# Attention keys: four of six row blocks by DMA and two copied on VectorE, the rows of ones set by GpSimd, six slots of key parts

## The chip, the cores and the metric

One Trainium2 chip, one launch on its 8 cores. Every core runs the same program on its own 256 of the 2048 queries (every eighth one) and on all 2048 keys; the cores do not talk to each other. The metric is the device time of the slowest core in microseconds (us). A second clock is used for places in the program: us from the start of the span of the profiled core.

## The reference, cut to what matters

```python
x = x + attn(layernorm(x))       # x: 1 x 2048 x 256, 16 heads of 16, causal
    Q = (X @ Wq.T + bq) * scale;  K = (X @ Wk.T + bk) * scale;  V = X @ Wv.T + bv
    scores = einsum('bqhd,bkhd->bhqk', Q, K)         # masked above the diagonal
    out = softmax(scores) @ V;  return out @ Wo.T + bo
x = x + ffn(layernorm(x))        # 8 experts 256 x 256, the best 2 of each row by a router
```

The scores must be close to float32, since `Wq` and `Wk` are drawn eight times larger than usual. A head has 16 dimensions only, so a plain score matmul would use 16 of TensorE's 128 rows.

## The kernel before

**Scores in parts.** Queries and keys are each cut into three bf16 parts (high, middle, low), whose sum is the float32 value. Of the nine products of a query part with a key part, six are kept; they are stacked along the contraction, 6 x 16 = 96 rows (`TERMS`, `SR`), so that one bf16 matmul gives a float32 score. `Qo` holds the query parts and `Ko` the key parts in that layout, one row for each (dimension, term) pair. Rows 96 to 98 (`SR` to `SX`) of `Ko` are ones, and the same rows of `Qo` get minus the row maximum, cut in three parts too, so that the score matmul subtracts the maximum by itself.

**How the layout is made.** For each of four chunks `c` of 512 keys and each half `f` of the features (eight heads), TensorE makes the keys ("K"), ScalarE writes their high part ("cut", `split_high`), VectorE the rest (`split_rest`, L842), ScalarE the middle part ("mid", L703) and VectorE or, for the first chunk, GpSimd the low part (L850, L989). These three lie in one of `K_SLOTS` slots of `parts_k`; `split_high` of the fifth and later items waits until the store out of its slot has landed. The SyncE queue (SP) stores the parts to a scratch in HBM, `k_parts` (L433, two stores of 384 KB a chunk), and reads them back into rows of `Ko` ("gather", L421): six DMAs a chunk, 256 KB each, one for each term. The queries go the same way (`q_parts`, L413, six DMAs of 128 KB). `place_ones` (L405) fills rows 96 to 98 of `Ko` for all chunks by three DMAs, each of which reads one row of 512 ones and writes it 64 times into one row of `Ko`.

**What sets the order.** `schedule()` writes out one list of items, `ORDER`; each engine runs through it and does its own share in that order. SP's share: store chunk 0, store the queries, gather chunk 0, gather the queries, store chunk 1, ones, gather chunk 1, stores of chunks 2 and 3, gather chunk 2, the small late inputs, gather chunk 3, the expert weights (`xT<-in_We`, L455). One DMA queue carries them all.

**Two passes.** For a group `g` of four heads and a block `b` of 32 queries the items "M" compute scores against a chunk `c` of keys (PE L521 into one of three banks `MB`) and VectorE takes their row maximum (L889, or L894 where the causal edge lies in the block). The first M of a chunk waits for its gather (`k_ops[c]`). Once a group's maxima are folded, GpSimd cuts them in three (L998 to L1001), TensorE turns them ("turn", L532), ScalarE puts them into `Qo` (L711). Then come 48 units: "S" n computes two tiles of transposed scores (PE L618), ScalarE takes the exponential, GpSimd clears what lies above the diagonal in the 32 units that touch it (L1007, L1008), and "PV" n, three units later, multiplies by the values (PE L639). The first 16 units are query block 0; its M items of chunks 0 and 1 come before or among them. The M items of query block 1 (chunks 0 to 3) are spread among units 6 to 35. The values "V" (PE L504) of chunks 2 and 3 lie among the first M items. The router and experts end the program.

## Time and profile before

| | |
|---|---|
| time of three executions, us | 166.43, 161.66, 163.09 (median 163.09) |
| the profiled execution, us | 161.17 |
| its span on the slowest core (core 0), us | 159.4 |
| spans of all cores, us | 156.2 to 159.4 |
| busy share of the span | PE 88%, VectorE 62%, ScalarE 43%, GpSimd 34% |
| chain that ended last | PE 52%, DMA 15%, VectorE 10%, SP's queue 7%, issue 7% |
| DMA | 17.42 MB, mean 109 GB/s, nearly all before 84 us |

The profiled execution took 1.8 us more than its span: that is what lies around the program. Busy shares are means over stages that differ: the chain of the work that ended last, and what each engine waited for, tell which stage is bound by what.

### The profile page before, as it was taken

The page shows a single profiled execution, that of the slowest core. Times are in us where ns is not written, and L with a number is a line of the kernel's source. Part 1 is how long each engine was busy: PE and PEld are TensorE (multiplying, and loading weights), DVE is VectorE, ACT ScalarE, POOL GpSimd, SP SyncE. Part 2 cuts the span into 40 slices and gives each one's busy share as a digit, 9 for nine tenths or more (in the row PEclk, how much of TensorE's full clock was granted, in tenths as well). Part 3 has the DMA queues.
Part 4 walks back from the last instruction along what each step waited for, and adds up shares of the span by engine and source line. Part 5 has one row for each costly group of instructions (what it writes and reads, how often), then busy time and mean ns, then how long its engine had stood idle before and what let it go on. Part 6 is the DMA issues. An engine that isn't in the chain of part 4 may idle for free.

```text
span 159.4 us, 4464 instructions; the slowest of 8 cores (156.2 to 159.4 us)
## 1 busy us (share of the span) xinstructions
PE 139.5 (88%) x1788; PEld 90.7 (57%) x1788; DVE 99.5 (62%) x297; ACT 69.1 (43%) x142; POOL 53.4 (34%) x126
## 2 busy tenths in 40 slices
PE   7949998999649399796699899998998999989993
PEld 2334763765316155464455566756665787768871
DVE  0675899673174416776265898999789312156892
ACT  3051674663150012766132657647656877300100
POOL 8612565000000001688253751830640551801000
PEclk9996999999975859999656999999999999999998
DMA  4699337999989999999980000000000000000100
GB/s 140 136 243 261 108 138 160 228 232 275 98 74 228 272 221 223 216 244 226 270 264 8 0 4 4 0 4 4 0 4 0 6 4 6 0 0 0 37 0 33
DMA packets 13253, 17.42 MB, mean 109 GB/s; under 512 B 2184, under 2 KB 12240, under 8 KB 12368
## 3 DMA queue, kind: packets, MB, share of 16 engines
q1 hardware_dynamic: 13232, 17.13, 45.3%
q8 instruction: 14, 0.23, 0.6%
q14 instruction: 7, 0.06, 0.1%
HBM read 13.13 MB, written 3.80 MB: 106 GB/s over the span
## 4 chain that ended last, share of the span: by engine, by line
PE 52%; DMA 15%; DVE 10%; SPq 7%; issue 7%; ACT 5%; POOL 2%; DVEq 0%; ACTq 0%
PE OB L639 12%; PE ST L618 9%; PE MB L521 8%; DMA k_parts<-parts_k 8%; PE ST L573 7%; DMA Ko<-k_parts 5%; SPq L421 4%; PE ST L504 3%; DVE pm L889 3%; PE MB L545 2%; SPq L413 2%; DMA x_sb<-in_X 2%; PE ST L495 2%; PE OB L573 2%; PE MB L540 1%
## 5 line engine op out<-in xcount | busy, mean ns | idle before, releaser
L889 DVE TENSOR_REDUCE pm<-MB 128x1 f32<-128x512 f32 x48 | 31.5, 686 | 11.1 <-PE MB L521 10.6
L521 PE MATMUL MB<-Ko,Qo 96*32 96x512 bf16 (+1 forms) x320 | 29.0, 405 | 9.7 <-DVE pm L894 3.8
L741 ACT ACTIVATE x_sb<-ST 128x512 f32<-128x512 f32 (+3 forms) x64 | 22.6, 410 | 19.8 <-PE ST L618 18.8
L639 PE MATMUL OB<-x_sb,Vg 128*32 128x128 f32 (+7 forms) x768 | 25.7, 255 | 0.3 <-ACT O_sb L731 0.3
L618 PEld LDWEIGHTS ST<-Qo,Ko 99*128 99x128 bf16 x384 | 20.4, 102 | 9.4 <-issue 7.2
L618 PE MATMUL ST<-Qo,Ko 99*128 99x128 bf16 (+7 forms) x384 | 25.2, 208 | 0.0
L894 DVE CUSTOM_DVE_ANT_0 junk<-MB,tri 128x256 bf16<-128x256 f32 (+1 forms) x32 | 17.3, 553 | 9.8 <-PE MB L521 9.8
L1007 POOL TENSOR_SCALAR x_sb<-x_sb 128x128 f32<-128x128 f32 x32 | 16.8, 524 | 14.2 <-ACT x_sb L741 14.2
L744 ACT ACTIVATE x_sb<-ST 128x1024 f32<-128x1024 f32 x16 | 16.2, 1023 | 9.1 <-PE ST L618 9.1
L998 POOL CAST mparts<-mr 128x4 bf16<-128x4 f32 x8 | 1.5, 194 | 53.2 <-DVE mr L856 53.1
L639 PEld LDWEIGHTS OB<-x_sb,Vg 128*32 128x32 f32 x768 | 16.2, 113 | 4.1 <-issue 0.9
L504 PE MATMUL ST<-wv,xT 128*128 128x256 f32 x64 | 18.5, 439 | 0.0
L521 PEld LDWEIGHTS MB<-Ko,Qo 96*32 96x32 bf16 x320 | 8.7, 102 | 15.8 <-issue 8.2
L495 PE MATMUL ST<-xT,wk 128*128 128x512 f32 x32 | 16.0, 642 | 0.8 <-ACT xT L684 0.8
L504 PEld LDWEIGHTS ST<-wv,xT 128*128 128x128 f32 x64 | 13.4, 218 | 3.8 <-issue 1.7
L1008 POOL TENSOR_TENSOR x_sb<-x_sb,edge 128x128 f32<-128x128 f32 x32 | 14.6, 456 | 2.7
L573 PE MATMUL ST<-xT 128*128 128x256 f32 x48 | 12.0, 387 | 0.0
L842 DVE SCALAR_TENSOR_TENSOR rest<-ST,bqk,parts_k 128x512 f32<-128x512 f32 x8 | 5.9, 747 | 8.9 <-ACT parts_k L695 8.9
L982 POOL TENSOR_TENSOR rs<-ve,neg_half 128x4 f32<-128x4 f32 (+2 forms) x7 | 5.9, 843 | 16.5 <-DVE ve L795 16.4
L684 ACT ACTIVATE Vg<-ST 128x512 f32<-128x512 f32 x8 | 4.8, 594 | 14.3 <-PE ST L504 14.2
L695 ACT ACTIVATE parts_k<-ST,bqk 128x512 bf16<-128x512 f32 x8 | 5.5, 686 | 11.2 <-DMA k_parts<-parts_k 6.2
L495 PEld LDWEIGHTS ST<-xT,wk 128*128 128x128 f32 x32 | 6.2, 203 | 7.1 <-issue 5.5
(99 smaller groups left out, 155.8 us busy)
## 6 DMA issues: line engine op xcount, KB each, us to landing
Ko<-k_parts SPq DMA_DIRECT2D x24, 256.0 KB, 6.0
k_parts<-parts_k SPq DMA_DIRECT2D x8, 384.0 KB, 8.4
xT<-in_We SPq DMA_DIRECT2D x8, 256.0 KB, 9.0
x_sb<-in_X SPq DMA_DIRECT2D x3, 512.0 KB, 9.5
Qo<-q_parts SPq DMA_DIRECT2D x6, 128.0 KB, 6.2
x_sb<-in_X SPq DMA_DIRECT2D x2, 256.0 KB, 3.2
q_parts<-parts_q SPq DMA_DIRECT2D x2, 192.0 KB, 4.1
xq<-in_Xq SPq DMA_DIRECT2D x1, 256.0 KB, 5.9
```

The source lines that it names most:

```text
L495: last = nc.tensor.matmul(bank, wk[:, a, P * f:P * (f + 1)], xT[:, a, CW * c:CW * (c + 1)], start=(a == 0), stop=(a == FC - 1))
L504: last = nc.tensor.matmul(bank[:, D * t:D * (t + 1)], xT[:, a, row:row + P], wv[:, a, :], start=(a == 0), stop=(a == FC - 1))
L521: last = nc.tensor.matmul(bank[BQ * j:BQ * (j + 1), 0:w], Qo[0:SR, (HG * g + j) % HF, f, BQ * b:BQ * (b + 1)], Ko[0:SR, c, HG * g + j, 0:w ...
L573: last = nc.tensor.matmul(bank[:, 0:F], xT2[:, qb, a, :], we_sb[:, a, F * e:F * (e + 1)], start=(a == 0), stop=(a == FC - 1))
L618: last = nc.tensor.matmul(ST[n % 2][:, k, j, 0:P - q0], Ko[0:SX, (kt + k) // TC, h, row:row + P], Qo[0:SX, h % HF, h // HF, P * qb + q0:P ...
L639: last = nc.tensor.matmul(OB[VW * j:VW * (j + 1), q0:P], Vg[:, kt + k, slot_of(g, j), :], probs[:, n % P_SLOTS, k, j, 0:P - q0], start=(kt ...
L741: last = nc.scalar.activation(probs[:, n % P_SLOTS, k, :, 0:w], ST[n % 2][:, k, :, 0:w], ACT.Exp, scale=SCALE)
L744: last = nc.scalar.activation(probs[:, n % P_SLOTS, :, :, :], ST[n % 2][:, :, :, :], ACT.Exp, scale=SCALE)
L889: nc.vector.tensor_reduce(first, bank[:, 0:w], AX.X, ALU.max).then_inc(read_dve, 1)
L894: nc.vector.tensor_tensor_reduce(out=junk[:, k % M_RING, 0:w], in0=bank[:, 0:w], in1=tri[:, CW - w:CW], scale=1.0, scalar=NEG, op0=ALU.add ...
L1007: link(nc.gpsimd.tensor_scalar(block_, block_, BIG, None, ALU.min))
L1008: nc.gpsimd.tensor_tensor(block_, block_, edge[:, :, :], ALU.mult).then_inc(mask_done, 1)
```

## The change

Seven edits, which belong together.

1. `Ko` gets another order of rows. Rows 0 to 31 hold high and middle key parts in turn, rows 32 to 63 hold the same again, rows 64 to 95 low and high parts in turn. `Qo`'s rows are placed to match, so that the same six products are summed. The queries still take six DMAs.
2. A gather of keys now issues four DMAs: two for rows 0 to 31 (semaphore `k_pair[c]`), two for rows 64 to 95 (`k_rest[c]`).
3. VectorE copies rows 0 to 31 to rows 32 to 63 (`double(c)`), one copy for each half of the heads, 32 partitions x 4096 bf16 each, two a chunk, eight in all. The first waits for `k_pair[c]`.
4. The first M of a chunk and half now waits for `k_rest[c]` and for that half's copy (`doubled`).
5. GpSimd sets the ones in `Ko` itself, by four memsets (3 partitions x 4096 float32, whose bits are two bf16 ones each), after the last normalisation of X; each waits for the one before. The three DMAs and the tile `ones` are gone.
6. `parts_k` has six slots, not four, so `split_high` of chunk 3 waits for the stores of chunk 0 and not of chunk 1.
7. The copies stand in `ORDER` as `("double", c)`: for chunk 0 before the keys of chunk 3, for chunk 1 ahead of `far[0]`, for chunk 2 at unit 5 and for chunk 3 at unit 10.

```diff
@@ -58,8 +58,12 @@
-PAIRS = [(q, k) for q in range(PARTS) for k in range(PARTS - q)]
-TERMS = len(PAIRS)
+Q_ROWS = [(0, 0), (1, 0), (32, 1), (33, 1), (64, 0), (65, 2)]
+K_PAIR = [(0, 0), (1, 1)]
+K_REST = [(64, 2), (65, 0)]
+TERMS = len(Q_ROWS)
+PAIR = 2 * DH
+ONE_TWICE = 1.0019378662109375
...
-K_SLOTS = 4
+K_SLOTS = 6
...
-    order += transposes(3) + [("ones",), ("gather", 1)] + middles(2) + values_of(1)[1:] + keys(3) + cuts(3)
+    order += transposes(3) + [("ones",), ("gather", 1)] + middles(2) + values_of(1)[1:] + [("double", 0)] + keys(3) + cuts(3)
...
-    order += [first] + near[:3] + middles(3) + [("gather", 2), ("late",), ("gather", 3)] + near[3:6] + [second] + near[6:]
+    order += [first] + near[:3] + middles(3) + [("gather", 2), ("late",), ("gather", 3)] + near[3:6] + [second] + near[6:] + [("double", 1)]
...
+    at[5].append(("double", 2))
+    at[10].insert(0, ("double", 3))
...
-                for n, (_, part) in enumerate(PAIRS):
-                    sp.dma_start(Ko[n:SR:TERMS, c, :, :].rearrange("p (f h) w -> p f (h w)", f=FC),
-                                 k_d[c, :, part].rearrange("f d n -> d f n")).then_inc(k_ops[c], 16)
+                for rows, landed in ((K_PAIR, k_pair[c]), (K_REST, k_rest[c])):
+                    for row, part in rows:
+                        sp.dma_start(Ko[row:row + PAIR:2, c, :, :].rearrange("p (f h) w -> p f (h w)", f=FC),
+                                     k_d[c, :, part].rearrange("f d n -> d f n")).then_inc(landed, 16)
...
-                    if item == FIRST_OF_KEYS[c]:
-
-                        pe.wait_ge(k_ops[c], 16 * TERMS)
+                    if item == FIRST_OF_KEYS[c, f]:
+
+                        pe.wait_ge(k_rest[c], 16 * len(K_REST))
+                        pe.wait_ge(doubled, FC * c + f + 1)
...
+            def double(c):
+
+                dve.wait_ge(k_pair[c], 16 * len(K_PAIR))
+                for f in range(FC):
+                    heads = slice(HF * f, HF * (f + 1))
+                    nc.vector.tensor_copy(Ko[PAIR:2 * PAIR, c, heads, :], Ko[0:PAIR, c, heads, :]).then_inc(doubled, 1)
...
+                elif item[0] == "ones":
+                    pool.wait_ge(normed, CHUNK_JOBS[NC - 1] + 1)
+                    for c in range(NC):
+                        nc.gpsimd.memset(Ko[SR:SX, c, :, :].rearrange("p h w -> p (h w)").bitcast(F32), ONE_TWICE)\
+                            .then_inc(ones_placed, 1)
+                        pool.wait_ge(ones_placed, c + 1)
```

On VectorE, before, the stretch from the last normalisation to the first maxima reads as follows (L842 is `split_rest`, first of chunk 2, then of chunk 3; L850 the low parts of chunk 2; L965 the cast of the identity; L894 the maximum of an M item at the edge).

```order
L820 TENSOR_SCALAR x_sb<-x_sb,mv,ta 128x256 x4
L842 SCALAR_TENSOR_TENSOR rest<-ST,bqk,parts_k 128x512 x2
L850 TENSOR_TENSOR parts_k<-rest,parts_k 128x512 x2
L842 SCALAR_TENSOR_TENSOR rest<-ST,bqk,parts_k 128x512 x2
L965 CAST id_b<-id_f 128x128
L894 ISA junk,pm<-MB,tri 128x256
```

The same stretch of VectorE in the changed kernel:

```order
L820 TENSOR_SCALAR x_sb<-x_sb,mv,ta 128x256 x4
L842 SCALAR_TENSOR_TENSOR rest<-ST,bqk,parts_k 128x512 x2
L850 TENSOR_TENSOR parts_k<-rest,parts_k 128x512 x2
L954 COPY Ko<-Ko 32x4096 x2
L842 SCALAR_TENSOR_TENSOR rest<-ST,bqk,parts_k 128x512 x2
L974 CAST id_b<-id_f 128x128
```

The two copies of chunk 0 stand ahead of `split_rest` of chunk 3, and so ahead of every maximum.

On GpSimd, in the changed kernel, from the last `rsqrt` (L991) to the first maxima that it cuts in three (L1007), with the semaphores that each row waits for:

```order
L991 TENSOR_TENSOR rs<-ve,neg_half 128x4 [waits var_ready] x2
L1034 MEMSET Ko 3x4096 [waits normed]
L1034 MEMSET Ko 3x4096 [waits ones_placed] x3
L1007 CAST mparts<-mr 128x4 [waits folded,ones_placed]
L1008 TENSOR_TENSOR mx<-mr,mparts 128x4 [waits pool_step]
```

Before, nothing stood between the first and the fourth of these rows. The memsets start when VectorE has ended the last normalisation (L820, the first row of the fences above), and so run beside the L842, L850 and L954 rows of VectorE.

## Rows read from the trace of the kernel before

**Rows 1.** The page: clock granted to TensorE in 40 slices of 3.98 us, in tenths.
```profile
PEclk9996999999975859999656999999999999999998
```

**Rows 2.** Who waited for whom: waiter, releaser, us in total, times, longest.
```profile
ACT parts_k L695 <- DMA k_parts<-parts_k: 6.2, 2, 4.2
...
PE MB L521 <- DVE pm L894: 3.8, 1, 3.8
...
PE MB L521 <- DMA Ko<-k_parts: 2.6, 1, 2.6
```

**Rows 3.** Timeline of SP's queue: start, length, line, what, how many, in us.
```profile
26.51 3.88 SPq L421 DMA_DIRECT2D Ko<-k_parts  x6
...
34.22 1.76 SPq L433 DMA_DIRECT2D k_parts<-parts_k  x2
36.02 4.01 SPq L405 DMA_DIRECT2D Ko<-ones  x3
```

**Rows 4.** Chain that ended last, 35 to 62 us: start, length, what, in us.
```profile
35.49 8.55 DMA k_parts<-parts_k
...
47.30 7.78 DMA Ko<-k_parts
...
55.21 0.29 PE MB L521 x4
```

**Rows 5.** Busy us by stretch: length, PE, PEld, DVE, ACT, POOL, clock, DMA share, GB/s.
```profile
34.00:38.00 4.00, 4.00 (x21) 3.04 (x20) 2.05 (x3) 3.20 (x6) 0.00 (x0) 1.00 0.99 225
...
42.00:44.00 2.00, 0.35 (x12) 0.00 (x0) 0.75 (x1) 0.12 (x1) 0.00 (x0) 1.00 0.80 28
```

**Rows 6.** Timeline of ScalarE, VectorE and TensorE, 36 to 64 us.
```profile
36.29 1.29 DVE L850 TENSOR_TENSOR parts_k<-rest,parts_k 128x512 bf16<-128x512 f32 x2 [0.74 <-ACT parts_k L703]
...
41.73 0.62 PE L521 MATMUL MB<-Ko,Qo 96*32 96x256 bf16 x12
...
44.85 0.75 DVE L842 SCALAR_TENSOR_TENSOR rest<-ST,bqk,parts_k 128x512 f32<-128x512 f32 x1 [1.94 <-ACT parts_k L695]
...
45.65 0.42 DVE L894 CUSTOM_DVE_ANT_0 junk<-MB,tri 128x256 bf16<-128x256 f32 x1
...
52.23 0.69 DVE L894 CUSTOM_DVE_ANT_0 junk<-MB,tri 128x512 bf16<-128x512 f32 x1
...
63.33 0.59 PE L618 MATMUL ST<-Qo,Ko 99*128 99x128 bf16 x8
```

**Rows 7.** DMA to landing of the first four key gathers (26.0 to 28.6 us), min/median/max.
```profile
DMA to landing us min/median/max: 4.2/4.7/5.4
```

**Rows 8.** Groups by line and form: count, busy us, mean ns of one.
```profile
L889 DVE TENSOR_REDUCE pm<-MB 128x1 f32<-128x512 f32 x48 | 31.5, 686 | 11.1 <-PE MB L521 10.6
L1013 POOL MEMSET Vg<- 128x4096 f32 x1 | 3.5, 3507 | 0.0
L827 DVE MEMSET zeros<- 128x256 uint32 x1 | 0.3, 272 | 0.8 <-PEq L1080 0.8
```

**Rows 9.** L820 of VectorE, durations in ns (min/median/max), 17 to 20 us.
```profile
L820 DVE TENSOR_SCALAR x_sb<-x_sb,mv,ta x4: 402/411/1272, 17.7 to 19.6; 128x256 f32<-128x256 f32 x4
```

**Rows 10.** Timeline of GpSimd at 18 us; VectorE and GpSimd at 135 us.
```profile
18.35 1.16 POOL L989 TENSOR_TENSOR parts_k<-rest,parts_k 128x512 bf16<-128x512 f32 x1 [1.09 <-ACT parts_k L703]
...
135.02 0.53 POOL L1007 TENSOR_SCALAR x_sb<-x_sb 128x128 f32<-128x128 f32 x1 [4.88 <-ACT x_sb L741]
...
135.06 0.29 DVE L913 COPY rec_wide<-rec 128x64 f32<-128x64 f32 x1
```

**Rows 11.** Busy us by stretch in the units (columns as in rows 5).
```profile
63.30:74.50 11.20, 9.79 (x238) 6.62 (x234) 8.57 (x23) 7.29 (x21) 8.56 (x26) 1.00 0.98 224
74.50:87.00 12.50, 10.09 (x143) 5.83 (x135) 6.08 (x13) 4.07 (x12) 5.31 (x12) 0.59 0.69 192
```

**Rows 12.** Timeline of TensorE at 77 us; last L820 of VectorE at 33 us.
```profile
32.89 0.40 DVE L820 TENSOR_SCALAR x_sb<-x_sb,mv,ta 128x256 f32<-128x256 f32 x1
...
77.20 0.61 PE L521 MATMUL MB<-Ko,Qo 96*32 96x512 bf16 x2 [2.42 <-issue]
```

More of the change, by code:

```diff
@@ L220 @@
 FIRST_M = [i for i in DVE_ITEMS if i[0] == "M"][0]
-FIRST_OF_KEYS = [[i for i in DVE_ITEMS if i[0] == "M" and i[3] == c][0] for c in range(NC)]
+FIRST_OF_KEYS = {(c, f): [i for i in DVE_ITEMS if i[0] == "M" and i[3] == c and HG * i[1] // HF == f][0]
+                 for c in range(NC) for f in range(FC)}
 def build_program(nc, X, Xq, WqT, WkT, WvT, WoT, bq, bk, bv, bo, Wr, We, be, ident, sumsel, trimask, edgemask, out):
@@ L254, in build_program @@
         iota = sb("iota", [P, E])
-        ones = sb("ones", [PARTS, CW], BF16)
         zeros = sb("zeros", [P, CW], BF16)
@@ L315, in build_program @@
             sem(n) for n in ("masks_loaded", "bo_loaded", "late_loaded", "we_loaded"))
-        consts_ready, pool_consts, v_frame, zeros_ready, ones_ready, ones_placed = (
-            sem(n) for n in ("consts_ready", "pool_consts", "v_frame", "zeros_ready", "ones_ready", "ones_placed"))
+        consts_ready, pool_consts, v_frame, zeros_ready, ones_placed = (
+            sem(n) for n in ("consts_ready", "pool_consts", "v_frame", "zeros_ready", "ones_placed"))
         dve_step, pool_step = sem("dve_step"), sem("pool_step")
@@ L325, in build_program @@
         q_ops = sem("q_ops")
-        k_ops = [sem(f"k_ops{c}") for c in range(NC)]
+        k_pair, k_rest = ([sem(f"{n}{c}") for c in range(NC)] for n in ("k_pair", "k_rest"))
+        doubled = sem("doubled")
         stream_ready, read_dve, read_act = sem("stream_ready"), sem("read_dve"), sem("read_act")
@@ L399, in _ @@
             sp.dma_start(edge[:, :, :], edgemask).then_inc(masks_loaded, 16)
-            def place_ones():
-                sp.wait_ge(ones_ready, 1)
-                for row in range(PARTS):
-                    sp.dma_start(Ko[SR + row:SR + row + 1, :, :, :].rearrange("p c h w -> p (c h) w"),
-                                 ones[row:row + 1, :].unsqueeze(1).broadcast_to([1, NC * H, CW])).then_inc(ones_placed, 16)
             def gather_queries():
@@ L411, in gather_queries @@
                     sp.wait_ge(stored[SPLITS.index(("Q", f))], 16)
-                for n, (part, _) in enumerate(PAIRS):
-                    sp.dma_start(Qo[n:SR:TERMS, :, :, :].rearrange("p j f q -> p (j f q)"),
+                for row, part in Q_ROWS:
+                    sp.dma_start(Qo[row:row + PAIR:2, :, :, :].rearrange("p j f q -> p (j f q)"),
                                  q_d[part].rearrange("d j f q -> d (j f q)")).then_inc(q_ops, 16)
@@ L437, in _ @@
                     store(split_item(item))
-                elif item[0] == "ones":
-                    place_ones()
                 elif item[0] == "gather queries":
@@ L607, in scores @@
                 if n == 0:
-                    pe.wait_ge(ones_placed, 16 * PARTS)
+                    pe.wait_ge(ones_placed, NC)
                     for before in PRO[-4:]:
@@ L947, in stream @@
                     dve.wait_ge(read_dve, DVE_ITEMS.index(item) + 1)
+            def double(c):
[3 more added lines that the diff above has]
+                    nc.vector.tensor_copy(Ko[PAIR:2 * PAIR, c, heads, :], Ko[0:PAIR, c, heads, :]).then_inc(doubled, 1)
             for item in ORDER:
-                if item[0] == "moments":
+                if item[0] == "double":
+                    double(item[1])
+                elif item[0] == "moments":
                     tiles, _, loaded = jobs[item[1]]
@@ L1010, in _ @@
             link(nc.gpsimd.memset(neg_half[:, :], -0.5))
-            nc.gpsimd.memset(ones[:, :], 1.0).then_inc(ones_ready, 1)
             frame = Vg[:, :, :, :].rearrange("p t h v -> p (t h v)").rearrange("p (n v) -> p n v", v=2 * VW)
```

## Prediction, made before the changed kernel was run

> **What bounds the kernel now.** I read the waits first, then followed the two that concern keys through the chain of waits, the timeline and the busy time by stretch. The span is 159.4 us, the execution 161.2, so 1.8 us lie around it; my sum starts from 161.2 and compares with that. The 161.2 are 1% under the median of the three runs (163.1), and the three differ by more.
>
> Two idle times of TensorE lie ahead of the units: 3.8 us in which the maxima wait for VectorE, and 2.6 us in which they wait for a gather of keys [rows 2]. The first: twelve matmuls fill the three banks at 41.73, but VectorE reads the first bank at 45.65 only, because it has `split_rest` of chunk 3 to do first, whose second half runs at 44.85 behind ScalarE [rows 6]. ScalarE waited for the stores of chunk 1 to leave their slots, 6.2 us in two waits [rows 2]. The second of those stores was issued at 35.49 and took 8.55 us, until 44.04 [rows 4]. So that one landing holds the slot, and also the gather of chunk 1, which starts behind it, whose last DMA takes 7.78 us and releases TensorE at 55.21 [rows 4]. The units start 8.1 us later, at 63.33 [rows 6].
>
> Why did the store take 8.55 us? SP issued it late: six gathers stand ahead of it, 3.88 us for six, 0.65 each [rows 3]. And the queue was slow: it moves 225 GB/s from 34 to 38 us, and 28 GB/s from 42 to 44 us while its engines are 80% busy [rows 5]. What lies in it then are the three DMAs of ones, issued from 36.02 [rows 3]: 192 KB, all written into three rows. They make the queue busy and nearly empty of bytes.
>
> From 63.33 on TensorE is the busiest engine: 9.79 of 11.2 us up to 74.5, then 10.09 of 12.5 at 0.59 of the clock [rows 11], with a hole of 2.42 us at 77.2 that no engine ends [rows 12]; its clock is full again from slice 22 on (87.7 us) [rows 1]. So a gain ahead of the units should reach the end.
>
> **The change, part by part.**
>
> *Fewer DMAs.* Ahead of the stores of chunk 1 SP issues two fewer, 2 x 0.65 = 1.3 us, and 512 KB fewer lie in the queue, 512/225 = 2.3 us. The ones are gone. The first four gathers took 4.2 to 5.4 us from issue to landing [rows 7]. The second store, issued at 35.49 - 1.3 = 34.2, lands at 41 if it finds the backlog shorter by 2.3 us and no ones behind it (6.8 us). At best it takes the 5.4 us of [rows 7] and lands at 39.6; at worst the ones cost it nothing and it lands at 44.04 - 2.3 = 41.7. I take 41: 3 us earlier.
>
> *Four gathers of chunk 1.* From 41, four issues of 0.65 put the last at 43; with up to 5.4 us to land that is 48.4. Before, the sixth landed at 55.08 [rows 4].
>
> *Six slots.* Chunk 3's high parts wait for nothing. That takes the 6.2 us of ScalarE away [rows 2]. VectorE would do `split_rest` of chunk 3 right behind the low parts of chunk 2, which end at 37.58 [rows 6].
>
> *The copies.* The trace has no bf16 copy in SBUF. At the reduce's rate (512 elements in 686 ns) 4096 elements take at most 5.5 us. By bytes at the rate of the zeros' memset (1 KB in 272 ns) 8 KB take 2.2 us, and 1.1 if half of the 272 ns are a fixed cost, which a short op can't tell [rows 8]. A dense 16-bit copy is nearest to that memset; I take 1.2 us and keep 1.1 to 5.5. So a chunk costs VectorE 2.4 us. The Trainium skill (VectorE: DVE Perf Modes, "Side-by-side: where the cycles go for N=2048 bf16") has four elements a cycle for such a copy; by its figures 4096 elements make an estimate of 1.2 us, and the sum would be the same.
>
> Undisturbed, chunk 0's two copies run from 37.6 to 40.0 and `split_rest` of chunk 3 (2 x 0.75 [rows 6]) to 41.6, when the first bank is full anyway (41.73). The first maximum moves from 45.65 to 41.9. From the first to the eighth maximum VectorE needs at most 7.2 us (45.65 to 52.92 [rows 6]), of which about 2 are TensorE at half clock; I take 5.2 to 7.2. So chunk 1's first copy starts at 47.1 to 49.1 and ends 1.2 later, about when the last gather lands. TensorE goes on at 48.4 to 50.3, not 55.2: 4.9 to 6.8 us earlier.
>
> *The ones on GpSimd.* Four memsets of 4096 float32 at 3.5 us [rows 8] are 14 us. They start when the last normalisation ends (32.89 + 0.40 [rows 12]) and end near 47.5, well ahead of the first unit that needs them (56 or later). If the copies wait, then for these. GpSimd has nothing else there: its busy time is 0 in [rows 5]. The copy of chunk 0 arrives at 37.6, in the second memset (36.9 to 40.4). VectorE does wait for GpSimd in this trace: one of four L820 takes 1272 ns where the median is 411 [rows 9], and that while L989 of GpSimd runs (18.35, 1.16 us); but a copy that starts 0.04 us into L1007 takes 0.29 us and ends before it does [rows 10]. So the price of a memset for a copy lies between nothing and the rest of the memset, 2.8 us, for the first copy. If that is lost once, the first maximum comes at 44.7 instead of 41.9, chunk 1's first copy ends at 51.1 to 53.1, and TensorE goes on 2.1 to 4.1 us earlier than now. Between the middles of waiting once (3.1) and of not waiting (5.9) I take **4.5 us earlier** at the gate of chunk 1. A page of rules speaks against the change here: the Trainium skill (SBUF — State Buffer, "Who interferes with whom") says that VectorE in a two-port mode and GpSimd lock each other out for a whole instruction. The L820 row agrees, the L913 row does not.
>
> *From the gate to the units* TensorE needs 8.1 us, and one slice of that (55.8 to 59.8) has half the clock, behind the wait for the gather [rows 1]. With a shorter wait up to 2.0 us of it come back, or nothing; I take 0.5.
>
> *Copies of chunks 2 and 3* fall in the units. VectorE has 8.57 of 11.2 us busy up to 74.5, and 6.08 of 12.5 from there to 87; GpSimd 8.56 of 11.2 in the first [rows 11]. 2.4 us fit into the 2.6 us that VectorE has left there, but not at the right moments: with three banks, TensorE waits whenever VectorE is 2 us late. I take +1.0 us for both, between 0 (the hole at 77.2 hides it) and 2.4 (all of chunk 2's copies, with chunk 3's hidden). Gathers 2 and 3 get earlier with the rest and are not waited for now.
>
> **Sum.** 161.2 - 4.5 - 0.5 + 1.0 = **157.2 us**; with the ends, 161.2 - 6.8 - 2.0 = 152.4 and 161.2 - 2.1 + 2.4 = 161.5.
>
> **Rivals.**
> *GpSimd gets in between the two copies of chunk 0* (the other sign). If a memset that waits is served before the next copy, as L989 got in between two L820 [rows 9, 10], then: first copy 40.4 to 41.6, third memset to 45.1, second copy to 46.3, `split_rest` to 47.8. The first maximum is at 47.8, 2.1 us later than before; with 7.2 us to the eighth and 1.2 for the first copy of chunk 1, TensorE goes on at 56.2, 1.0 us later. Sum 161.2 + 1.0 + 1.0 = 163.2 us. It decides once the copies' waits together pass 3.9 us (55.2 less the 50.3 of the slower undisturbed case and the 1.0 of the units); here they are 5.9. For it: the full lock of the L820 row, in which GpSimd came first by 0.03 us. Against it: the L913 row. By the same rule of the Trainium skill this is what would happen, since the one that issues first gets the ports.
>
> *Copies at one element at a time*, 5.5 us: chunk 0's two end at 48.6, the first maximum is at 50.1, chunk 1's first copy ends at 62.8, 7.6 us late, and in the units 22 us of copies meet 9.0 idle us of VectorE (2.6 and 6.4) [rows 11]: 13 more at worst, half of it taken, 175 us. For it only that the trace has no such copy.
>
> *The units take the gain back*: TensorE comes to the hole at 77.2 with the expert weights still in the queue, and GpSimd, 76% busy up to 74.5, is held off by the copies of chunk 2. Then 2 to 3 of the 5 us go: 160 us. The other way round, if the hole closes and the clock of slices 19 to 21 (0.6, 0.5, 0.6) [rows 1] stays up, half of the 5 us lost there may come back: 154 us.
>
> **How the numbers follow.** Forecast 0.50 (153 to 159, since its middle is 157.2), gain taken back 0.12 (160), GpSimd in between 0.30 (163.2), slow copies 0.04 (175), more than the forecast 0.04 (154 and less). From 153 to 164 lie some 0.85. Over 2% means beyond 158.0 or 164.4 from 161.2, about what a measurement of this kernel can tell from no change. Faster by that: most of the forecast and what lies below it, 0.50. Slower: the slow copies and a part of the third case, 0.14. Within: 0.36.
>
> **What would show each step.** The second store of chunk 1 lands near 41 and no stretch at 28 GB/s is left; L695 of ScalarE waits for no DMA; each L954 takes 1.2 us where GpSimd rests. Decisive is the second L954: if it starts near 38.8 or 41.6 and takes 1.2 us the forecast stands, if it ends near 46 the rival does. The first L894 should start at 42 to 44.5, the first row of L618 (then with a new line number) near 58.3. The forecast is wrong if the time from that row to the end, 96.1 us now, grows by more than 2 us.

## The result, and the profile after

| | before | changed |
|---|---|---|
| median of four executions, us | 163.42 (161.66 to 166.43) | 170.64 (169.40 to 182.05) |
| ratio changed to before | | 1.041, 95% interval 1.025 to 1.057 |
| the profiled execution, us | 161.17 | 169.67 |
| spans of the eight cores, us | 156.2 to 159.4 | 161.8 to 167.6 |

The changed kernel is slower by 4.1%. The forecast was 157.2 us, with a range of 153 to 164: it missed in sign and in range. Some executions of these kernels were disturbed, with cores of one die slower at a granted clock of 0.82 or less (0.85 and more in the others): the means of spans below leave them out, and a ratio, which uses only executions near the kernel's fastest, is given where enough of those were left.

The page of the changed kernel is of core 1 (before: core 0). Its line of the granted clock answers to [rows 1]; the groups of L1034 and L954 are the two operations that the change brought.

```profile
span 167.6 us, 4467 instructions; the slowest of 8 cores (161.8 to 167.6 us)
PE   7979798997048697997998999999999999998993
PEclk9999999999956789555555559999999999999999
PE 56%; DVE 23%; issue 8%; DMA 5%; ACT 3%; SPq 2%; POOL 2%; DVEq 0%; POOLq 0%
L1034 POOL MEMSET Ko<- 3x4096 f32 x4 | 16.0, 3992 | 6.7 <-DVE x_sb L820 6.5
L954 DVE COPY Ko<-Ko 32x4096 bf16<-32x4096 bf16 x8 | 15.6, 1983 | 0.1
```

Four things are in it. DMA fell from 15% to 5% of the chain and VectorE rose from 10% to 23%. TensorE is idle in slice 11 and mostly in slice 12 (42 to 50 us). A memset of three partitions takes as long as one of 128 (3507 ns in [rows 8]) or longer. And TensorE's clock, full again from 87.7 us on before, is at half here in eight slices in a row, to some 100 us.

Who waited for whom, core 1 of the changed kernel (columns as in [rows 2]):

```profile
PEld MB L521 <- DVE pm L894: 7.9, 2, 7.7
PE MB L521 <- DVE pm L894: 7.3, 1, 7.3
ACT parts_k L703 <- DVE rest L842: 6.6, 2, 4.4
POOL Ko L1034 <- DVE x_sb L820: 6.5, 1, 6.5
PE MB L521 <- DVE Ko L954: 2.1, 1, 2.1
```

Both waits for DMA of [rows 2] are gone. In their place the wait for VectorE grew from 3.8 to 7.3 us, and 2.1 us are a wait for a copy. The timeline of VectorE and GpSimd says why (core 1, columns as in [rows 6]):

```profile
31.88 16.14 POOL L1034 MEMSET Ko<- 3x4096 f32 x4 [6.51 <-DVE x_sb L820]
...
34.82 1.29 DVE L850 TENSOR_TENSOR parts_k<-rest,parts_k 128x512 bf16<-128x512 f32 x2 [0.74 <-ACT parts_k L703]
36.14 8.42 DVE L954 COPY Ko<-Ko 32x4096 bf16<-32x4096 bf16 x2
44.60 1.41 DVE L842 SCALAR_TENSOR_TENSOR rest<-ST,bqk,parts_k 128x512 f32<-128x512 f32 x2
...
45.92 2.18 DVE L974 CAST id_b<-id_f 128x128 bf16<-128x128 f32 x1
46.05 2.05 DVE L894 CUSTOM_DVE_ANT_0 junk<-MB,tri 128x256 bf16<-128x256 f32 x1
...
48.19 1.26 PE L521 MATMUL MB<-Ko,Qo 96*32 96x512 bf16 x12 [7.31 <-DVE pm L894]
...
54.40 2.35 DVE L954 COPY Ko<-Ko 32x4096 bf16<-32x4096 bf16 x2
55.76 0.29 PE L521 MATMUL MB<-Ko,Qo 96*32 96x256 bf16 x4 [2.06 <-DVE Ko L954]
```

The two copies of chunk 0 take 8.42 us (3.89 and 4.61); the two of chunk 1 take 2.35. The difference is GpSimd's memsets, which run from 31.88 to 48.02. The first two take 3.51 us each and the last two 4.48, longer by most of a copy: memset and copy are served in turn, each waiting for the other's end. The cast of `id_b`, a 0.22 us operation before, takes 2.18 and ends with the fourth memset (48.10 and 48.02), and the three maxima behind it, recorded with 2.05, 1.71 and 1.10 us, end only then. `split_rest` (L842) and the low parts (L850) keep their 0.75 and 0.69 us each beside a memset. On all eight cores the copies of chunk 0 took 3.88 to 3.89 and 4.61 us. The gather of chunk 1, for whose sake the change is made, landed at 45.2 on this core; TensorE could start on it at 55.76 only, after 2.06 us of waiting for VectorE's first copy.

The DMA queue did get better. The stretches of [rows 5] on core 1 of the changed kernel:

```profile
34.00:38.00 4.00, 4.00 (x13) 2.21 (x12) 3.23 (x4) 2.49 (x5) 3.94 (x2) 1.00 0.63 203
...
42.00:44.00 2.00, 0.00 (x0) 0.00 (x0) 2.00 (x1) 0.00 (x0) 1.94 (x2) 1.00 0.91 198
```

The stretch at 28 GB/s is gone: the slowest of the four from 34 to 48 us moves 168.

The second loss is in the units. It is read best on a core whose clock is still full when the copies of chunk 2 come, core 3 (copies, their neighbours on GpSimd and TensorE):

```profile
70.91 2.49 DVE L954 COPY Ko<-Ko 32x4096 bf16<-32x4096 bf16 x2
...
71.06 2.48 POOL L1016 TENSOR_SCALAR x_sb<-x_sb 128x128 f32<-128x128 f32 x1
...
73.43 1.29 DVE L889 TENSOR_REDUCE pm<-MB 128x1 f32<-128x512 f32 x2
...
74.17 0.40 PE L521 MATMUL MB<-Ko,Qo 96*32 96x512 bf16 x4 [1.57 <-DVE pm L889]
...
75.14 1.03 ACT L741 ACTIVATE x_sb<-ST 128x512 f32<-128x512 f32 x2 [3.26 <-PE ST L618]
```

And the same core by stretch (columns as in [rows 5]):

```profile
68.00:73.00 5.00, 4.25 (x114) 2.67 (x112) 4.17 (x9) 3.50 (x10) 4.61 (x10) 1.00 0.64 205
73.00:78.00 5.00, 3.83 (x50) 2.67 (x50) 3.89 (x10) 1.62 (x3) 4.44 (x12) 0.70 0.01 3
78.00:83.00 5.00, 5.00 (x86) 2.84 (x83) 4.04 (x8) 1.99 (x7) 3.22 (x4) 0.50 0.00 2
83.00:88.00 5.00, 4.42 (x55) 2.49 (x48) 3.79 (x10) 1.03 (x2) 2.40 (x6) 0.50 0.01 3
88.00:93.00 5.00, 4.93 (x85) 3.12 (x86) 3.26 (x12) 2.36 (x8) 2.88 (x9) 0.50 0.00 0
93.00:98.00 5.00, 5.00 (x91) 3.02 (x84) 3.30 (x9) 1.98 (x4) 2.20 (x3) 0.75 0.01 3
```

For 2.49 us VectorE reads no bank, all three banks `MB` stay full, and TensorE, which takes its items in order, has nothing to do from 72.6 to 74.17. GpSimd's masking, 0.52 us by itself, is held for 2.48 and so the "PV" behind it too. The wait itself costs 1.6 us. But the clock fell to its lower level (1.2 GHz) at 75.0, and came back only at 95.5. A fall at this place is nothing new: before, TensorE of the same core idled for 2.68 us and its clock was at half from 76.2 to 86.4 (timeline of TensorE, core 3 of the kernel before):

```profile
76.97 0.61 PE L521 MATMUL MB<-Ko,Qo 96*32 96x512 bf16 x2 [2.68 <-issue]
```

What is new is how long it lasts, 20.5 us and not 10.2.

### The profile page after: what moved, and what is told of

Its sections match the earlier page's. It is cut to its first block, busy times and chain, and to the rows that moved or that the text cites. A ratio compares the mean times of both kernels' runs of the same rounds, so it can differ in the third digit from the quotient of the medians.

```text
span 167.6 us, 4467 instructions; the slowest of 8 cores (161.8 to 167.6 us)
## 1 busy us (share of the span) xinstructions
PE 146.3 (87%) x1788; PEld 95.0 (57%) x1788; DVE 115.1 (69%) x305; ACT 69.8 (42%) x142; POOL 73.1 (44%) x129
## 4 chain that ended last, share of the span: by engine, by line
PE 56%; DVE 23%; issue 8%; DMA 5%; ACT 3%; SPq 2%; POOL 2%; DVEq 0%; POOLq 0%
PE OB L639 12%; PE ST L618 10%; PE MB L521 9%; PE ST L573 7%; PE ST L503 5%; DMA x_sb<-in_X 5%; DVE Ko L954 5%; DVE pm L889 4%; DVE st L790 3%; PE ST L494 2%; PE MB L545 2%; DVE x_sb L820 2%; DVE rest L842 2%; PE OB L573 2%; PE MB L540 2%
## 5 line engine op out<-in xcount | busy, mean ns | idle before, releaser
L521 PE MATMUL MB<-Ko,Qo 96*32 96x512 bf16 (+1 forms) x320 | 32.1, 441 | 11.5 <-DVE pm L894 7.3
L618 PEld LDWEIGHTS ST<-Qo,Ko 99*128 99x128 bf16 x384 | 22.5, 109 | 11.9 <-issue 6.9
L639 PE MATMUL OB<-x_sb,Vg 128*32 128x128 f32 (+7 forms) x768 | 28.2, 274 | 0.0
L618 PE MATMUL ST<-Qo,Ko 99*128 99x128 bf16 (+7 forms) x384 | 27.6, 219 | 0.0
L1016 POOL TENSOR_SCALAR x_sb<-x_sb 128x128 f32<-128x128 f32 x32 | 18.6, 580 | 16.2 <-ACT x_sb L741 16.2
L894 DVE CUSTOM_DVE_ANT_0 junk<-MB,tri 128x256 bf16<-128x256 f32 (+1 forms) x32 | 17.9, 656 | 7.7 <-PE MB L521 7.7
L639 PEld LDWEIGHTS OB<-x_sb,Vg 128*32 128x32 f32 x768 | 17.7, 122 | 4.2 <-issue 1.0
L1034 POOL MEMSET Ko<- 3x4096 f32 x4 | 16.0, 3992 | 6.7 <-DVE x_sb L820 6.5
L1007 POOL CAST mparts<-mr 128x4 bf16<-128x4 f32 x8 | 2.6, 323 | 34.3 <-DVE mr L856 34.3
L954 DVE COPY Ko<-Ko 32x4096 bf16<-32x4096 bf16 x8 | 15.6, 1983 | 0.1
L494 PE MATMUL ST<-xT,wk 128*128 128x512 f32 x32 | 14.7, 597 | 0.8 <-ACT xT L684 0.8
L991 POOL TENSOR_TENSOR rs<-ve,neg_half 128x4 f32<-128x4 f32 (+2 forms) x7 | 5.9, 842 | 16.5 <-DVE ve L795 16.4
L684 ACT ACTIVATE Vg<-ST 128x512 f32<-128x512 f32 x8 | 4.8, 596 | 15.5 <-PE ST L503 15.5
```

Of the source, the lines that this page charges most:

```text
L494: last = nc.tensor.matmul(bank, wk[:, a, P * f:P * (f + 1)], xT[:, a, CW * c:CW * (c + 1)], start=(a == 0), stop=(a == FC - 1))
L521: last = nc.tensor.matmul(bank[BQ * j:BQ * (j + 1), 0:w], Qo[0:SR, (HG * g + j) % HF, f, BQ * b:BQ * (b + 1)], Ko[0:SR, c, HG * g + j, 0:w ...
L618: last = nc.tensor.matmul(ST[n % 2][:, k, j, 0:P - q0], Ko[0:SX, (kt + k) // TC, h, row:row + P], Qo[0:SX, h % HF, h // HF, P * qb + q0:P ...
L639: last = nc.tensor.matmul(OB[VW * j:VW * (j + 1), q0:P], Vg[:, kt + k, slot_of(g, j), :], probs[:, n % P_SLOTS, k, j, 0:P - q0], start=(kt ...
L894: nc.vector.tensor_tensor_reduce(out=junk[:, k % M_RING, 0:w], in0=bank[:, 0:w], in1=tri[:, CW - w:CW], scale=1.0, scalar=NEG, op0=ALU.add ...
L954: nc.vector.tensor_copy(Ko[PAIR:2 * PAIR, c, heads, :], Ko[0:PAIR, c, heads, :]).then_inc(doubled, 1)
```

## The experiments

Eleven of the twelve are compared by where the first maximum ends, where the first unit (the first L618) starts, how long it is from there to the end, and how much of that lies at the lower clock (without the last stretch at half clock, which runs to the end of the trace). These numbers are means over the eight cores of the profiled execution, in us. The twelfth, e12, has no row, since its profiled execution is one of those left out. The column "spans" is the mean of the cores' spans over all the others (20 of the kernel before, 3 to 5 of each changed one).

| kernel | gather of chunk 1 lands | first maximum | first unit | first unit to end | of it at half clock | spans | median time |
|---|---|---|---|---|---|---|---|
| before | 54.3 | 45.5 | 62.9 | 95.0 | 8.1 | 159.0 | 163.42 |
| changed | 45.8 | 48.6 | 64.2 | 99.7 | 17.9 | 164.4 | 170.64 |
| e1_ones_dma | 50.4 | 42.4 | 59.2 | 101.5 | 24.3 | 159.4 | 164.61 |
| e2_ones_early | 49.1 | 41.8 | 57.1 | 101.7 | 23.9 | 157.2 | 161.47 |
| e3_before_slots6 | 53.8 | 42.1 | 62.6 | 96.2 | 10.7 | 157.7 | 162.56 |
| e4_before_ones_early | 52.1 | 44.6 | 60.1 | 96.2 | 10.7 | 156.4 | 162.58 |
| e5_two_chunks | 48.3 | 42.3 | 56.7 | 95.6 | 9.0 | 153.7 | 158.77 |
| e6_no_copies | 53.9 | 42.8 | 62.9 | 96.4 | 9.8 | 159.5 | 166.53 |
| e7_early_split | 48.9 | 42.2 | 57.4 | 96.6 | 7.3 | 153.9 | 159.69 |
| e8_memset_behind | 48.3 | 43.2 | 61.3 | 102.2 | 22.2 | 164.1 | 168.75 |
| e9_memset_two_chunks | 47.5 | 49.3 | 64.9 | 92.3 | 1.7 | 156.8 | 162.88 |
| e10_before_both | 52.2 | 42.2 | 61.2 | 95.8 | 9.4 | 157.3 | 167.14 |
| e11_memset_placed | 47.1 | 42.8 | 58.9 | 97.9 | 15.5 | 156.7 | 161.27 |

The runs were made on three chips, four kernels on each with the kernel before beside them: 165.40 us for e1 to e4, 165.19 for e5 to e8, 163.89 for e9 to e12. Where no ratio is given (e2, e4, e6, e10, e12), the median is uncertain by several us, and "spans" is the firmer number. One profiled execution is not the mean either: that of e2 has spans of 158.8 us in the mean against 157.2 over all, that of e1 160.6 against 159.4, that of the kernel before 157.9 against 159.0, that of e5 152.4 against 153.7.

**The memsets away: is it they that hold the copies?** The changed kernel with its ones placed by the three DMAs of before, at the old place in SP's order (e1, shown) or behind SP's first loads (e2).

```diff
-                        nc.gpsimd.memset(Ko[SR:SX, c, :, :].rearrange("p h w -> p (h w)").bitcast(F32), ONE_TWICE)\
-                            .then_inc(ones_placed, 1)
...
+                elif item[0] == "ones":
+                    place_ones()
```

> Undoes one part: the changed kernel with its ones set by the three DMAs of the kernel before, at their old place; the copies, the four gathers and six slots stay, GpSimd sets nothing. Theory A (the memsets of GpSimd hold the ports and the copies of chunk 0 wait for them): both copies of chunk 0 take 1.2 us, the first maximum is read at 42 to 43 us and not at 46 to 48, the first unit starts at 59 to 61 us, and the time falls to 160 to 164 us. Theory B (the copies of chunks 2 and 3 in the units cost the time, by themselves): from the first unit to the end stays at 99 us or more on most cores (96 before), and of the 6 us lost at least 3 remain. Theory C (the loss lies ahead of the units and is that of VectorE's own 2.4 us a chunk): no change against the changed kernel, 168 us.

> The changed kernel with its ones by the three DMAs, but issued at the start of the program, behind the loads of the inputs, where the queue of SP idles from 12 to 19 us. Theory A: as in the run with the ones at their old place, and the queue is also free at 42 us, so the second store of chunk 1 lands near 38 to 40, the gate of chunk 1 opens near 48 and the first unit starts at 56 to 58 us; 156 to 159 us in all if the units take no longer than before, 160 to 163 if they take the 4 us more that theory B gives them. If the early ones delay the stores of chunk 0, everything behind moves by at most 2 us.

e1: 164.61 us, ratio 0.989 (0.976 to 1.003), no change against before that is clear of noise. e2: 161.47 us (159.18 to 163.68), no ratio. The timeline of VectorE and TensorE in e1, core 1 (L964 is the copy, L984 the cast, L904 the maximum):

```profile
38.10 2.35 DVE L964 COPY Ko<-Ko 32x4096 bf16<-32x4096 bf16 x2
40.49 1.58 DVE L852 SCALAR_TENSOR_TENSOR rest<-ST,bqk,parts_k 128x512 f32<-128x512 f32 x2
41.99 0.22 DVE L984 CAST id_b<-id_f 128x128 bf16<-128x128 f32 x1
...
42.22 0.62 PE L531 MATMUL MB<-Ko,Qo 96*32 96x256 bf16 x12
42.72 0.42 DVE L904 CUSTOM_DVE_ANT_0 junk<-MB,tri 128x256 bf16<-128x256 f32 x1 [0.51 <-PE MB L531]
```

Every copy takes 1.2 us, the cast 0.22, and VectorE is there before the bank is full. The first unit starts 5.0 us earlier than in the changed kernel (e1), 7.1 in e2. So the memsets are the cause at the start. But the time from the first unit to the end did not come back: it is 101.5 us, 6.5 more than before, and still some 4 more if all of the 2.3 us are taken off by which these two profiled executions lie apart from their means. The second loss is not the memsets'.

**The parts of the change that are not the copies.** The kernel before with six slots (e3), and with its ones placed behind SP's first loads (e4).

```diff
-K_SLOTS = 4
+K_SLOTS = 6
...
+            place_ones()
...
-                elif item[0] == "ones":
-                    place_ones()
```

> One part alone: the kernel before with six slots of key parts. The first maximum moves from 45.7 to 42 us; the gather of chunk 1, which holds TensorE at 55 us, starts where it did. If that gather is what binds, nothing is won at the gate (55 us) but the clock of TensorE may hold: 160 to 163.5 us. If the slots were what bound, the first unit starts 3 us earlier and the time is 158 to 160 us.

> One part alone: the kernel before with its three DMAs of ones issued at the start, behind the loads. If the ones are what makes the queue slow at 42 to 47 us, no stretch near 28 GB/s is left there, the second store of chunk 1 lands at 41 to 42 and not at 44, the sixth gather of chunk 1 at 50 to 51 and not at 55, and the time falls by 3 to 4 us to 159 to 160. If the ones only lay in a queue that waited for something else, nothing changes (163 us).

e3: 162.56 us, ratio 0.981 (0.968 to 0.993). e4: 162.58 us (159.82 to 168.83), no ratio. Six slots move the first maximum by 3.4 us and the first unit by 0.3: TensorE then waits the longer for the gather. The waits of e3 (core 5) have

```profile
PE MB L521 <- DMA Ko<-k_parts: 7.7, 1, 7.7
```

where [rows 2] had 2.6. Its ratio is below 1, and its spans are 1.3 us shorter than before over all executions, while the profiled one shows no gain; where this gain comes from is open. The two waits ahead of the units were in a row, and taking away the first alone fills the second. Early ones shorten the second store of chunk 1 from 8.7 to 6.8 us between issue and landing (means of eight cores), and the first unit comes 2.8 us earlier (e4 was expected at 159 to 160 us, and missed that). In e1, with two gathers fewer but the ones still behind the store, it takes 8.3 us, and 6.6 in the changed kernel and 6.4 in e2, without the ones there. So in both pairs the ones slowed that store by some 2 us, and the shorter backlog gave 0.4. They are not all that can slow it: in e6, without them, it takes 8.0.

**The units' copies.** e2 with copies for chunks 0 and 1 only, chunks 2 and 3 by six DMAs each (e5); without any copy, six DMAs for all chunks (e6); with all eight copies, but no two in one unit (e7, the second half of the diff). `DOUBLED` is (0, 1) in e5 and empty in e6.

```diff
+K_AGAIN = [(32, 0), (33, 1)]
...
-                for rows, landed in ((K_PAIR, k_pair[c]), (K_REST, k_rest[c])):
+                more = [] if c in DOUBLED else K_AGAIN
+                for rows, landed in ((K_PAIR, k_pair[c]), (K_REST + more, k_rest[c])):
...
-    at[5].append(("double", 2))
-    at[10].insert(0, ("double", 3))
+    for n, c, f in ((5, 2, 0), (10, 3, 0), (14, 2, 1), (17, 3, 1)):
+        at[n].insert(0, ("double", c, f))
```

> As the run with early ones (copies, six slots, ones by DMA at the start), but chunks 2 and 3 get their rows 32 to 63 by two more DMAs again, so that no copy is left in the units. Theory B (the copies of chunks 2 and 3 make the units longer: VectorE is held 2.4 us twice, TensorE waits, its clock falls): from the first unit to the end 93 to 97 us on every core, not 98 to 104; the first unit stays at 56 to 59; in all 154 to 157 us. Theory D (the units are longer because they start earlier, while the queue of DMAs and the values are behind): 98 us or more remain, 160 to 162 us in all.

> The same without any copy: all four chunks by six DMAs in the new order of rows, six slots, ones by DMA at the start. It tells what the two copied chunks bring: the stores of chunk 1 land 1 to 2 us later than with four gathers of chunk 0, the gather of chunk 1 ends at 50 to 52 us, not 49, but VectorE has 4.8 us less to do ahead of the gate. Theory E (what the copies save in the queue, they cost on VectorE): the same as the run with copies of two chunks within 1 us, 155 to 158 us. If the copies pay, 2 us more.

> The run with early ones again, all eight copies kept, but those in the units taken apart: first halves at units 5 and 10, second halves (needed only from unit 20) at units 14 and 17, so that VectorE is held for 1.2 us at a time and not 2.4. If it is the length of the block against three banks that stops TensorE, from the first unit to the end takes 93 to 97 us, as without the copies, and the time is 155 to 158 us. If it is the VectorE time itself, or the ports that GpSimd's masks need, half or more of the extra 4 to 6 us stays: 158 to 161 us.

e5: 158.77 us, ratio 0.964 (0.950 to 0.977). e7: 159.69 us, ratio 0.969 (0.955 to 0.983). Both are faster than before, though neither as fast as its first theory had it (154 to 157 and 155 to 158 us); e7's time lies in the range of its rival, and the stages have to decide. The time from the first unit to the end is 95.6 and 96.6 us against 101.7 in e2: of the 6.1 us that the copies in pairs cost, 1.0 is left with single ones, where the rival had half or more. The clock rows of the pages of e2 and e7, one behind the other:

```profile
PEclk9999999999985895555555579999999999999999
```

```profile
PEclk9999999999998697555999999999999999999999
```

The same four copies, 1.2 us each, make that stretch 5.1 us longer in two pairs than one by one in the profiled executions; over all executions the spans are 157.2 and 153.9 us, so the pairs cost 3 us rather than 5 (the medians, of which e2's is uncertain, are only 1.8 apart). A pair outlasts what the three banks hold, a single copy does not. In e7, core 3, a copy leaves VectorE away for 1.22 us, and the longest wait it makes is 0.83 us:

```profile
65.20 1.22 DVE L964 COPY Ko<-Ko 32x4096 bf16<-32x4096 bf16 x1
...
65.31 1.42 POOL L1027 TENSOR_TENSOR x_sb<-x_sb,edge 128x128 f32<-128x128 f32 x1
...
66.78 0.32 PE L650 MATMUL OB<-x_sb,Vg 128*32 128x32 f32 x16 [0.83 <-POOL x_sb L1027]
```

e6: 166.53 us (162.68 to 172.77), no ratio, where 155 to 160 was expected. Without copies the first unit is as late as before (62.9), since six gathers take 10.4 us from the first issue to the last landing; four take 7.4 to 7.8 where the ones are not in the queue. Between e5 and e6 the gather of chunk 1 lands 5.6 us, the first unit starts 6.2 us and the spans are 5.8 us apart: that is what the copies of chunks 0 and 1 bring, once nothing holds them.

**The memset moved, the copies left.** The changed kernel, but the memsets wait for the copies of chunk 0.

```diff
-                    pool.wait_ge(normed, CHUNK_JOBS[NC - 1] + 1)
+                    pool.wait_ge(doubled, FC)
```

> The changed kernel with one wait changed: the four memsets of GpSimd start behind the two copies of chunk 0 and no longer behind the last normalisation. Theory A (lock of the ports, whoever comes first): the copies of chunk 0 take 1.2 us each, the first memset starts where they end, near 39 us, the cast of the identity (also a two-port operation) waits for it once, up to 3 us, so the first maximum is at 43 to 45 us; chunk 1's copies, at 48 to 50 us, wait for a memset again, up to 3.5 us each. In all 1 to 4 us under the changed kernel, 165 to 168 us. Rival: the memsets slow VectorE wherever they run; then the same as the changed kernel, 169 us.

168.75 us, ratio 1.024 (1.010 to 1.038). By the time alone the rival (169 us) would do as well, but the trace does not have the memsets slow VectorE wherever they run: the first maximum comes at 43.2 and the copies of chunk 0 take 1.2 us. The lock went to the next place, as the timeline of core 1 has it:

```profile
36.69 2.35 DVE L954 COPY Ko<-Ko 32x4096 bf16<-32x4096 bf16 x2
...
39.10 15.17 POOL L1034 MEMSET Ko<- 3x4096 f32 x4 [13.19 <-DVE Ko L954]
...
46.78 8.57 DVE L954 COPY Ko<-Ko 32x4096 bf16<-32x4096 bf16 x2
50.97 0.34 PE L521 MATMUL MB<-Ko,Qo 96*32 96x256 bf16 x4 [4.88 <-DVE Ko L954]
```

Now the copies of chunk 1 take 4.04 and 4.61 us. The maxima, which VectorE reads from PSUM beside the memsets, keep their 0.42 and 0.69 us, but for the three behind the held cast, which end with it.

**The two losses apart, and both mended.** The changed kernel with its memsets, but copies for chunks 0 and 1 only (e9). The changed kernel with two memsets behind each of the first two pairs of copies, and units with one copy each as in e7 (e11, shown).

```diff
-                    pool.wait_ge(normed, CHUNK_JOBS[NC - 1] + 1)
                     for c in range(NC):
+                        pool.wait_ge(doubled, FC * (1 + c // 2))
```

> The changed kernel with its memsets of GpSimd as they are, but the keys of chunks 2 and 3 gathered with six DMAs each, so that no copy stands in the units. The start stays as it is in the changed kernel: the copies of chunk 0 take about 3.9 and 4.6 us, the cast of id_b about 2.2 us, the first maximum ends at 47.4 to 50.4, the first unit starts at 62.7 to 66.4. If the two copies one behind the other in a unit are what made the time from the first unit to the end grow from 92 to 96 us to 97 to 104 us, that time falls back to 94 to 97 us here and the kernel takes 163 to 165 us, no change against the kernel before (half of the loss of 7 us is then the memsets', half the units' copies). If the late start itself brings the longer units, with or without copies, that time stays at 97 to 104 us and the kernel takes 169 to 171 us.

> The changed kernel with its memsets, but two of them behind the copies of chunk 0 and two behind those of chunk 1 (each waits on the count of copies), and each unit with one copy at most (chunk 2 in units 5 and 14, chunk 3 in units 10 and 17). If it is only the copies and the cast that a memset shuts out, and only while it runs, then chunk 0's and chunk 1's copies take 1.2 us each, the cast some 2.1 us, the first maximum ends at 42 to 44 us, the first unit starts at 57 to 60 us, the time from there to the end is 95 to 98 us, and the kernel takes 158 to 161 us, as e7_early_split (159.7) did without any memset. If memsets also slow what VectorE reads of PSUM, or the copies of the units have a price of their own beside where they stand, it takes 163 us or more.

e9: 162.88 us, ratio 0.997 (0.984 to 1.011), against 1.041 with the units' copies. The first unit is as late as in the changed kernel (64.9), and the rest takes 92.3 us instead of 99.7: without the units' copies the memsets leave the kernel as fast as before, and e1 shows that without the memsets the units' copies do too. Together they cost 4%; with neither, and the ones set early by DMA (e5), the kernel gains 3.6%. In the spans, against the 153.7 us of e5, the memsets alone (e9) cost 3.1 us, the units' copies alone (e2) 3.5 and both 10.7 (between the chips the kernel before differs by 0.7): more than the two added, and no run shows why. The same stretches as above, of core 0, the second slowest of e9, whose units start late too (67.1):

```profile
73.00:78.00 5.00, 4.64 (x129) 3.20 (x126) 3.79 (x9) 3.39 (x11) 4.43 (x13) 1.00 1.08 265
78.00:83.00 5.00, 3.16 (x85) 1.84 (x77) 2.66 (x7) 2.58 (x7) 2.91 (x8) 1.00 0.57 183
83.00:88.00 5.00, 4.84 (x116) 3.31 (x112) 4.78 (x14) 2.56 (x8) 3.50 (x9) 1.00 0.01 3
88.00:93.00 5.00, 4.07 (x97) 2.62 (x95) 4.14 (x11) 2.58 (x7) 4.25 (x10) 1.00 0.01 3
```

The clock is full in all four, although TensorE idled for 1.84 us in one go up to 80.4, longer than in the changed kernel ahead of its fall.

e11: 161.27 us (160.94 to 161.65), ratio 0.990 (0.982 to 0.999). The operations of the change as it has them (core 2):

```profile
37.10 2.35 DVE L954 COPY Ko<-Ko 32x4096 bf16<-32x4096 bf16 x2
...
39.51 7.07 POOL L1034 MEMSET Ko<- 3x4096 f32 x2 [13.19 <-DVE Ko L954]
...
40.99 2.12 DVE L974 CAST id_b<-id_f 128x128 bf16<-128x128 f32 x1
...
47.19 2.35 DVE L954 COPY Ko<-Ko 32x4096 bf16<-32x4096 bf16 x2
```

The same instructions as in the changed kernel in other places, and 0.990 of before instead of 1.041. Against e7, which has no memset, 1.6 us remain. The cast still waits (the first maximum is 0.6 us later), the first unit is 1.5 us later, and 15.5 us lie at half clock instead of 7.3. It was expected at 158 to 161, and missed that by a little.

**Two that decide little.** The kernel before with six slots and early ones (e10), against e6 to see whether the place of the rows matters, and e5 again (e12).

> The kernel before with six slots and with its three DMAs of ones at the start, its six gathers of a chunk with rows a stride of six apart. It differs from the kernel without any copy (e6_no_copies, 166.5 us) only in which rows of Ko a gather writes: six blocks of rows each 2 apart there, all 96 rows with a stride of 6 here. If the place of the rows is why e6_no_copies was slow (stores of chunk 1 landing at 43.2 us in the middle, the gather at 53.7), the gather here lands two or more us earlier and the time is 158 to 161 us. If it is that high parts of chunk 3, no longer held back, and their stores crowd the queue, the gather lands at 52 to 56 us and the time is 163 to 166 us. Either way the copies' own gain is read against this run: e2_ones_early took 161.5 and e5_two_chunks 158.8 us.

> The same kernel as e5_two_chunks (158.8 us), to see on the same chip as the other three whether it stays the fastest: 157 to 160 us, 3 to 4% under the kernel before. If e11_memset_placed is within 1.5 us of it, copies in the units cost next to nothing once each unit has one.

e10: 167.14 us (161.07 to 170.70), no ratio. Its gather lands 1.7 us before e6's and takes 9.6 us instead of 10.4; its lowest time is 161.07, that of e6 162.68. The spans are 157.3 and 159.5 us, but on two chips: whether the place of the rows matters stays open. e12: 162.33 us (157.93 to 171.73), no ratio. Its median says nothing, but the spans of its three executions that count are 153.9 us in the mean, on another chip, against 153.7 in e5: they agree with e5.

## Why the prediction was wrong

Its sum has two places, the gate to the units and the units. As means of eight cores: the first unit was to come 5.0 us earlier (4.5 and 0.5) and came 1.35 later, a miss of 6.35; from there to the end it was to be 1.0 longer and is 4.7 longer, a miss of 3.7. Together the spans grew by 6.05. The prediction's own test, more than 2 us of growth from that row to the end, turned against it too.

*Fewer DMAs, six slots, price of a copy: right in direction and nearly in size.* The second store of chunk 1 landed at 36.6 to 39.9 us against a forecast of 41. Of the 5.1 us in the means (43.5 to 38.4), 1.2 are an earlier start of the gathers ahead of it in that execution, 1.7 the two issues fewer (forecast 1.3) and 2.2 a shorter way. A copy that nothing holds takes 1.21 to 1.30 us, forecast 1.2; the zeros' memset gave 2.2, or 1.1 if half of its time was fixed, so that the right value was chosen and not derived. ScalarE waits for no store. The estimate by the Trainium skill (VectorE: DVE Perf Modes, "Side-by-side: where the cycles go for N=2048 bf16") was 1.2 us too, and these rows agree with it. The two gathers fewer were to move that landing by 2.3 us by themselves (44.04 to 41.7) and moved it by 2.25 (e1 against before, 43.45 to 41.2). The ones were given the 0.7 us from 41.7 to 41, and were worth 1.7 to 2.0 (e1 against the changed kernel, before against e4, both from issue to landing).

*The undisturbed case: right in size.* It gave a first maximum that starts at 41.9 us, so ends at 42.3, and a first unit 4.9 to 8.8 us earlier than before. e2 has an end at 41.8 and 5.8 us; e1, with its ones still in the queue, 42.4 and 3.7; e11, with the memsets placed, 42.8 and 4.0.

*"Between the middles of waiting once (3.1) and of not waiting (5.9) I take 4.5 us": the step that failed first.* It asked only whether the first copy waits for the memset that is running, and gave the case of both copies waiting 0.30. On all eight cores the order was copy, memset, copy, memset, and a third wait that no case had: the cast of `id_b` behind the fourth memset. The rival was nearest: it had the second copy end near 46 (43.8 to 46.8 on the eight cores), the first maximum start at 47.8, so end at 48.2 (48.6), and all behind it 1.0 us later (the first unit 1.35). A part of that nearness is luck: its second copy ended at 46.3, 1.3 us later than the measured mean, and so made up for most of the 2.0 us of the cast, which it lacked. Its two waits are 2.8 and 3.5 us by its own times, 6.3 together; the 5.9 it names is the delay of the first maximum. The two rows that spoke about the lock were weighed as equals, and they are not the same case: L842, L850 and the maxima never wait beside a memset, while L954 and the cast always did where a memset ran. The L913 row, a copy that did not wait, had a 0.5 us TENSOR_SCALAR beside it, not a memset. The Trainium skill (SBUF — State Buffer, "Who interferes with whom") has the lock held for a whole instruction; for memsets the 3.89, 4.61 and 4.48 us agree with it. The prediction named that page and gave the case three chances in ten.

*"I take +1.0 us for both, between 0 and 2.4": the term that was mis-sized.* It was bounded by VectorE's time: 2.4 us of copies in 2.6 us of slack. That is right for the wait, 1.6 us on core 3. What followed had no term: the clock. The columns from the first unit to the end and of the half clock show it. Over the thirteen kernels the time from the first unit to the end runs from 92.3 us with 1.7 us at half clock to 102.2 with 22.2, and between e9 and e2 each us at half clock costs (101.7 - 92.3) / (23.9 - 1.7) = 0.42 us. By that line, from e9, before should take 95.0 (it does), e5 95.4 (95.6) and the changed kernel 99.1 (99.7). e7 and e8 lie 1.9 and 1.3 us above it. So of the 4.7 us some 4.1 (0.42 x 9.8) go with the clock. That is an upper value. The line is read over kernels, which differ in more than the clock, and not from an experiment on the clock alone; between the cores of one and the same kernel each us at half clock goes with 0.26 us only (all thirteen kernels, each core against its kernel's mean), which makes 2.5 of the 4.7. The rest is what the copies cost by themselves, waits as those 1.6 us.

That the pairs bring the long stretches is shown: a stretch of 20 us or more at half clock in the units stands in 25 of the 32 cores of the four kernels with pairs there (changed, e1, e2, e8), and in 2 of the 72 cores of the nine without, none of them in e7, which has the same copies one by one, or in e9. How they do it is not shown. The length of TensorE's wait does not decide: 1.57 us were followed by 20.5 us at half clock (changed, core 3), 2.68 by 10.2 (before, core 3), 3.23 by 10.2 (e5, core 3) and 1.84 by none (e9, core 0). And on core 1 of the changed kernel the clock fell at 66.5 us, ahead of the units' copies, and stayed down for 34.1.

*The start's gain reaches the end*, the first part claimed. It did not in full: e5 starts its units 8.1 us before e9 and takes 3.3 us longer for the rest, 3.1 of them by the line above. The kernel before is itself slowed by its clock.

*The chances.* The rival of the other sign gave 163.2 us; even it would have been 7.4 us short of the median (6.5 of the profiled execution), since it took the units' copies at the same 1.0.

## What to carry to other kernels

A GpSimd memset beside VectorE holds up what VectorE copies or casts in SBUF at that time, and each further memset catches the next one: put them where VectorE mostly reads PSUM, as e11 did (its cast was still caught), or let a DMA set the constant early, as e2 did. An operation put into a loop that keeps TensorE fed through a few banks should be split to less than the banks cover: the same four copies made the kernel 3 to 5 us longer in pairs than one by one. Price such a stall not by its length alone but with the clock that it may take along, and when two waits stand in a row (here the slots and the gather), count only what is left after the second.
